# First attention of a four-part transformer kernel: the value and output weights multiplied together once, the weighted sums written as rows of the output

## The chip, the cores and the metric

The kernel runs on one core of a Trainium2 chip. The metric is the time of one execution on the device, in microseconds (us), as the median of several runs. The core has five engines with a queue of instructions each: TensorE (PE; its loads of the stationary operand are shown as PEld), VectorE (DVE), ScalarE (ACT), GpSimd (POOL) and SyncE (SP), which here starts the transfers between memory and the on-chip buffers and closes the program's phases. A queue works strictly in the order in which the program was written, and waits on semaphores for the others.

## The reference

The input x is 8 sequences of 1024 rows with 256 numbers each, all in float32. The result is

```python
x = x + attention_a(layernorm(x))
x = x + ffn(layernorm(x))
x = x + attention_b(layernorm(x))
x = x + ffn(layernorm(x))
```

Only `attention_a` is changed. With 16 heads of 16 numbers, all of which are shared between the heads (there is no private part), it is

```python
share = x @ W_share + b_share                 # queries and keys, the same for every head
v = (x @ Wv + bv) split in 16 heads of 16
att = softmax(causal(share share^T / 4))       # one and the same matrix for all 16 heads
y = att @ v, heads put side by side            # so y = att @ (x @ Wv + bv)
y = y @ Wo + bo
```

Because all heads use the same weights `att`, y is one product of `att` with all 256 columns of v. The rows of `att` sum to 1, so the same result can be written as att @ (x @ (Wv Wo)) + (bv Wo + bo).

## The kernel before

One sequence at a time goes through attention a, the feed-forward part (ffn), attention b and the ffn again. The 1024 rows lie as 8 tiles of 128 rows. The heavy part is attention b, whose 16 heads are done in 4 groups; all else of this sequence and the next is put beside these groups.

The program is a chain of phases, each closed by a barrier: every engine drains, SP clears the semaphores and releases them (L403 and L514 to L519). Phase 0 loads the first weights. The weights phase (phase 1) quantises the ffn weights and does attention a of sequence 0 beside it. Two more phases follow, then the four group phases n = 0 to 3 of each of the 8 sequences (6 of them in a loop), and a last one. `tasks` (L458) says what stands beside a group's attention b. Attention a (`att_a`) stands in group phase n = 1, behind the projection for the next group. It is there 7 times; these 7 phases are called A-phases below, and with the weights phase `att_a` runs 8 times.

Within a phase, each engine's instructions are put in order by hand-written times: every step of `attend` (attention b) and of a side task yields a time, and `side_by_side` (L77) takes the smallest one first. `run_phase` (L470) stretches a side task's times so that it fills the group: the stretch is the length of the group over the sum of the tasks' lengths, at most 1.2. The length 62.0 of att_a is in L448. The times set only the order; what waits for what is set by semaphores.

In `attend`, "E" steps are scores of this group (PE L821 and L822, exponential on ACT L1165), each chunk of four followed by its weighted sums (PE L786) once POOL has masked the diagonal (L654). "X" steps are scores of the next group, needed for their row maxima alone (PE L804 and L807 for the mask, reduced by DVE at L1409). E and X steps share a ring of 3 banks of PSUM, where PE writes its results. The X steps of the next group start after E step 32 and go on to four E steps from the end. "O" steps turn the group's sums round (ACT L1171, PE L830, DVE L1426 and L1429).

`att_a` normalises x (DVE L1320 to L1329, ACT L1177) and then, for 4 pairs of tiles: PE turns the pair round (L841), ACT copies it (L1198), PE makes the shared queries and keys (L871) and the values (L878), ACT and DVE write the former in two halves of precision (L1205, L1444), and DVE writes the values with bv added (L1447). Scores for the maxima (PE L922, L924; DVE L1453) and scores for the exponentials (PE L938, ACT L1215, POOL L669) follow. The last part has 8 rounds, one for each tile of rows `qt`. The weighted sums (PE L895, qt + 1 products of 128x257 in float32, the 257th column being the sum of the weights) go to one of two banks. DVE takes the reciprocal of that column (L1471) and scales the sums (L1474). PE turns the result round (L846), ACT copies it (L1184), PE multiplies it by Wo (L852), and DVE adds it to x (L1482). POOL has added bo to x beforehand (L662). A float32 product shows as two records for each instruction.

## Time and profile before

| | us |
|---|---|
| median of 3 runs | 4474.66 (4474.34 to 4489.24) |
| the profiled execution | 4490.28 |
| its span, first to last instruction | 4488.5 |
| busy: PE | 3523.7 (79%) |
| busy: DVE | 2763.7 (62%) |
| busy: ACT | 1546.1 (34%) |
| busy: POOL | 1745.0 (39%) |
| mean granted TensorE clock, share of full speed | 0.895 |

The profiled execution lies at the upper end of the three runs. An engine's busy time says how long it worked, not whether something waited for it; the barriers between phases mean that time is won or lost phase by phase. The releases of SP (L519) mark the phases' ends: phase 0 ends at 16.9 us and the weights phase at 122.1 us after the span's start. The A-phases in the loop run from 952.5 to 1070.4 us, from 1488.4 to 1606.3, and so on. PEclk is the granted TensorE clock, 1.00 being 2.4 GHz and 0.50 being 1.2 GHz.

### The profile page before, as it was taken

How to read it: one execution, taken by the hardware profiler on the slowest of the kernel's cores; microseconds unless marked ns; L12 is line 12 of the kernel's file. 1: busy time of each engine (PE TensorE's matmuls, PEld its weight loads, DVE VectorE, ACT ScalarE, POOL GpSimd, SP SyncE). 2: the span in 40 equal slices, each digit the busy share in tenths (PEclk: the TensorE clock that was granted, in tenths of full speed). 3: DMA queues.
4: the chain of work that ended last, by engine and by line, in shares of the span. 5: the costliest groups of instructions: out<-in, count | busy, mean ns of one | idle time of the engine just before them, and what ended most of it. 6: DMA issues, size and time to landing. Idle time of an engine off the chain costs nothing.

```text
span 4488.5 us, 58198 instructions
## 1 busy us (share of the span) xinstructions
PE 3523.7 (79%) x20618; PEld 1877.9 (42%) x20618; DVE 2763.7 (62%) x6542; ACT 1546.1 (34%) x3130; POOL 1745.0 (39%) x2542
## 2 busy tenths in 40 slices
PE   5568877888877887788777887778877788778876
PEld 3332534444444444344343443444444344434334
DVE  6735474865839556485656757476573865849437
ACT  2213333333333433243332333433333333324342
POOL 2621153542626335261443514444152532516216
PEclk8778988899988998899888998889988899989988
DMA  1012011121011210202102111112101121020210
GB/s 59 1 47 71 20 24 36 34 64 36 3 43 27 64 36 3 69 1 64 36 3 69 38 29 36 32 38 64 27 13 36 34 64 36 4 67 3 67 26 10
DMA packets 96911, 160.62 MB, mean 36 GB/s; under 512 B 13904, under 2 KB 33232, under 8 KB 95568
## 3 DMA queue, kind: packets, MB, share of 16 engines
q1 hardware_dynamic: 94976, 156.03, 13.7%
q8 instruction: 172, 2.82, 0.3%
q14 instruction: 147, 1.20, 0.1%
q10 hardware_dynamic: 1616, 0.58, 0.1%
HBM read 81.05 MB, written 58.72 MB: 31 GB/s over the span
## 4 chain that ended last, share of the span: by engine, by line
PE 37%; DVE 25%; POOL 14%; issue 11%; ACT 6%; DMA 4%; SPq 1%; POOLq 0%; ACTq 0%; DVEq 0%; another core or an unknown queue 0%
DVE NM L1409 7%; PE PS L1097 5%; POOL HQ L728 4%; PE PS L963 3%; PE PS L786 3%; DMA BIG<-content_parts_d 3%; PE PS L852 2%; PE PS L821 2%; PE PS L1036 2%; PE PS L822 2%; POOL SC L722 2%; ACT XN L1177 2%; DVE ST L1320 2%; PE PS L1102 2%; PE PS L804 2%
## 5 line engine op out<-in xcount | busy, mean ns | idle before, releaser
L1165 ACT ACTIVATE BIG<-PS 128x512 f32<-128x512 f32 (+3 forms) x1536 | 700.6, 488 | 858.2 <-PE PS L822 855.1
L1409 DVE TENSOR_REDUCE NM<-PS 128x1 f32<-128x512 f32 (+3 forms) x1536 | 799.1, 545 | 121.8 <-PE PS L807 105.2
L804 PE MATMUL PS<-BIG 128*128 128x512 f16 (+3 forms) x1536 | 490.2, 351 | 308.9 <-DVE NM L1409 211.5
L821 PE MATMUL PS<-BIG 128*128 128x512 f16 (+3 forms) x1536 | 515.1, 343 | 110.3 <-ACT BIG L1165 49.9
L963 PE MATMUL PS<-WGU_hi,SC 128*128 128x352 f16 x2048 | 485.7, 329 | 64.2 <-DVE SC L1526 47.6
L654 POOL TENSOR_SCALAR_AFFINE_SELECT BIG<-BIG 128x512 f32<-128x512 f32 x256 | 182.3, 712 | 871.5 <-ACT BIG L1165 870.3
L822 PE MATMUL PS<-QX,KX 128*128 128x512 f16 (+3 forms) x1536 | 510.8, 340 | 0.0
L678 POOL TENSOR_TENSOR SC<-SC 128x512 f32<-128x512 f32 x128 | 161.8, 1264 | 838.4 <-DVE SC L1568 838.4
L804 PEld LDWEIGHTS PS<-BIG 128*128 128x128 f16 x1536 | 150.4, 100 | 587.9 <-DVE NM L1409 412.1
L722 POOL TENSOR_TENSOR SC<-SC 128x352 f16<-128x352 f32 x256 | 238.3, 931 | 334.5 <-DVE SC L1358 324.8
L786 PE MATMUL PS<-BIG,VB 128*32 128x512 f32 (+3 forms) x3072 | 351.8, 532 | 18.3 <-POOL BIG L654 17.4
L821 PEld LDWEIGHTS PS<-BIG 128*128 128x128 f16 x1536 | 153.1, 100 | 433.0 <-ACT BIG L1165 189.7
L1249 ACT ACTIVATE SC<-PS 128x768 f16<-128x768 f16 x256 | 207.3, 810 | 330.7 <-PE PS L1018 329.7
L963 PEld LDWEIGHTS PS<-WGU_hi,SC 128*128 128x128 f16 x2048 | 193.2, 102 | 231.8 <-issue 87.3
L1036 PE MATMUL PS<-WD_hi,SC 128*128 128x256 f16 x1536 | 252.0, 285 | 32.8 <-ACT SC L1249 32.8
L963 PE MATMUL PS<-WGU_lo,SC 128*128 128x352 f16 x1024 | 252.4, 330 | 0.0
L1243 ACT ACTIVATE SC<-PS 128x352 f32<-128x352 f32 x256 | 118.3, 462 | 339.4 <-PE PS L963 338.8
L807 PE MATMUL PS<-TRI,IDB 128*128 128x128 bf16 x1024 | 233.3, 231 | 0.0
L1566 DVE TENSOR_TENSOR SC<-PS,COS 128x512 f32<-128x512 f32 x128 | 88.0, 688 | 221.7 <-PE PS L1091 163.4
L728 POOL TENSOR_TENSOR HQ<-SC,BMH 128x352 f16<-128x352 f16 x256 | 208.7, 815 | 0.0
L728 POOL TENSOR_TENSOR HQ<-SC,BMHT 128x352 f16<-128x352 f16 x256 | 199.3, 779 | 20.1
L822 PEld LDWEIGHTS PS<-QX,KX 128*128 128x128 f16 x1536 | 155.9, 102 | 85.8 <-issue 44.0
(189 smaller groups left out, 6480.2 us busy)
## 6 DMA issues: line engine op xcount, KB each, us to landing
BIG<-rope_parts_d SPq DMA_DIRECT2D x192, 256.0 KB, 3.9
rope_parts_d<-SC SPq DMA_DIRECT2D x128, 256.0 KB, 2.4
BIG<-content_parts_d SPq DMA_DIRECT2D x128, 128.0 KB, 5.5
XU<-n_L_attn_a_hidden_states SPq DMA_DIRECT2D x8, 1024.0 KB, 5.9
content_parts_d<-SC SPq DMA_DIRECT2D x64, 128.0 KB, 2.6
XV<-XU SPq DMA_DIRECT2D x8, 1024.0 KB, 4.6
out_y<-XV SPq DMA_DIRECT2D x8, 1024.0 KB, 5.0
content_parts_d<-CLQ SPq DMA_DIRECT2D x32, 128.0 KB, 2.6
```

What stands on the lines that cost most here:

```text
L722: po.tensor_tensor(HV, H1, H2, ALU.subtract).then_inc(h_rounded, 1)
L728: po.tensor_tensor(blocks(HQ[:, i % 2, j, 0:HH]), blocks(HV), spread(scale, HH // BLK), ALU.mult).then_inc(hq_parts, 1)
L786: last = mm(PS[32 * s:32 * s + 32, 3 + c, q0 - 512 * c:512], VB[:, g % 2, kt, s, :], PT[:, n % 2, s, 0:q1 - q0], start=(kt == 0), stop=(kt ...
L804: last = mm(o[:, 0:w], q[:, s, qt * P:(qt + 1) * P], kk[:, s, k0:k1], start=True, stop=not diagonal)
L807: last = mm(o[:, w - P:w], IDB[:, :], TRI[:, :], start=False, stop=True)
L821: mm(o[:, 0:q1 - q0], kk[:, s, kt * P:(kt + 1) * P], q[:, s, q0:q1], start=True, stop=False)
L822: mm(o[:, 0:q1 - q0], KX[:, s, kt * P:(kt + 1) * P], QX[:, q0:q1], start=False, stop=True).then_inc(e_psum, 1)
L963: last = mm(o[:, 0:HH], XQP[:, xh, at:at + P], WGU[wh][:, k, n0:n0 + HH], start=(n_mm == 0), stop=(n_mm == 5))
L1036: last = mm(o[:, 0:C], HQT[:, half, hh * 384 + j * P:hh * 384 + (j + 1) * P], WD[wh][:, 3 * half + j, :], start=(n_mm == 0), stop=(n_mm == ...
L1097: last = mm(o, w[:, k, g, :], XTB[:, k, cols], start=(k == 0), stop=(k == KC - 1))
L1165: ac.activation(PT[:, n % 2, s, 0:q1 - q0], ring(u, kind)[:, 0:q1 - q0], ACT.Exp, scale=SCALE_B).then_inc(e_done, 1)
L1409: ve.tensor_reduce(out, o[:, 0:k1 - k0], AX.X, ALU.max, negate=True).then_inc(m_done, 1)
```

## The change

Wv and Wo are multiplied once, in the weights phase (`fold`): PE turns the four 128x128 blocks of Wv and two blocks of the broadcast bv round, ACT copies them, PE makes Wv Wo and bv Wo, ACT overwrites WV with the product, and DVE adds bv Wo to BO. WO is therefore loaded in phase 0, on ACT's queue, and no longer by SP afterwards. From then on the values are x @ (Wv Wo): they have no bias, and ACT writes them (in `shared`) where DVE did. Weighted sums of such values are rows of the output already: each round is now the products, the reciprocal, and one DVE instruction that scales the sums and adds them to x. The turning round, the copy and the product by Wo are gone from all 8 rounds. The rounds stand 1.3 apart in the hand-written times where they stood 2 apart, and the length of att_a is 54.0. (Line numbers in the diff's new lines are those of the changed kernel.)

```diff
@@ -23,7 +23,7 @@
 HCH = ((0, 128), (128, 128), (256, 96))
-FIRST_LOADS, LATER_LOADS = 19, 13
+FIRST_LOADS, LATER_LOADS = 20, 12
 KPN = "(k p) n -> p k n"
@@ -247,7 +247,7 @@
         VA = SC[:, 1536:1536 + NT * 257].rearrange("p (t n) -> p t n", t=NT)
-        YA = SC[:, 3592:3848]
+        WVT, BVT = SC[:, 4224:4736], SC[:, 4736:4992]
         XNF = XN[:, :, :].rearrange("p t n -> p (t n)")
@@ -445,7 +447,7 @@
 
-        OUT_B, LATENTS, ATT_A = ("out_b", (), 10.5), ("latents", (), 24.0), ("att_a", (), 62.0)
+        OUT_B, LATENTS, ATT_A = ("out_b", (), 10.5), ("latents", (), 24.0), ("att_a", (), 54.0)
         XU_PARTS, XV_PARTS = [(tuple(range(n)), tuple(range(n, NT))) for n in (XU_FIRST, XV_FIRST)]
@@ -582,7 +584,7 @@
             close(0)
-            for dst, src in ((WO, wo), (WKV, wkv), (WQ, wq), (WOB, wob)):
+            for dst, src in ((WKV, wkv), (WQ, wq), (WOB, wob)):
                 load(dst[:, :, :], src.rearrange(KPN, p=P))
@@ -658,6 +660,8 @@
                 pool.wait_ge(xn_ready, NT)
+                if not before:
+                    pool.wait_ge(bias_ready, 1)
                 po.memset(VA[:, :, C:C + 1], 1.0).then_inc(ones_ready, 1)
@@ -854,6 +858,25 @@
             def att_a(t0, kf, before):
+                def fold():
+                    for mb in range(KC):
+                        for ib in range(KC):
+                            at = (KC * mb + ib) * P
+                            tr(PS[:, 2, at:at + P], WV[:, ib, mb * P:(mb + 1) * P], IDF[:, :])
+                    for mb in range(KC):
+                        last = tr(PS[:, 3, mb * P:(mb + 1) * P], BV[:, mb * P:(mb + 1) * P], IDF[:, :])
+                    last.then_inc(fold_psum, 1)
+                    pe.wait_ge(fold_ready, 2)
+                    for ib in range(KC):
+                        for mb in range(KC):
+                            at = (KC * mb + ib) * P
+                            mm(PS[:, 4, ib * C:(ib + 1) * C], WVT[:, at:at + P], WO[:, mb, :],
+                               start=(mb == 0), stop=(mb == KC - 1))
+                    for mb in range(KC):
+                        last = mm(PS[:, 3, 256:512], BVT[:, mb * P:(mb + 1) * P], WO[:, mb, :],
+                                  start=(mb == 0), stop=(mb == KC - 1))
+                    last.then_inc(fold_psum, 1)
+
                 def transposes():
@@ -873,6 +896,8 @@
                             pe.wait_ge(va_ready, p)
+                        elif not before:
+                            pe.wait_ge(fold_ready, 3)
                         for j in range(2):
@@ -881,14 +906,14 @@
                     for qt in range(NT):
-                        yield t0 + (42 + 2 * qt) * kf
+                        yield t0 + (42 + 1.3 * qt) * kf
                         o = PS[:, 5 + qt % 2, :]
                         if qt == 0:
                             pe.wait_ge(ae_done, NCH)
                             pe.wait_ge(acausal_done, NT)
                             pe.wait_ge(ones_ready, 1)
                         if qt >= 2:
-                            pe.wait_ge(ya_ready, qt - 1)
+                            pe.wait_ge(o_added, qt - 1)
                         for kt in range(qt + 1):
@@ -896,18 +921,9 @@
 
-                def outputs():
-                    for qt in range(NT):
-                        yield t0 + (44.4 + 2 * qt) * kf
-                        pe.wait_ge(ya_ready, qt + 1)
-                        if qt >= 1:
-                            pe.wait_ge(o_added, qt)
-                        if qt == 0 and not before:
-                            pe.wait_ge(loaded, 16 * LATER_LOADS)
-                        out_rows(qt, YA, WO, B7)
-                        yield t0 + (45.2 + 2 * qt) * kf
-                        out_product(qt, WO, B7)
-
+                if not before:
+                    yield t0
+                    fold()
                 yield from side_by_side(transposes(), products())
@@ -937,7 +953,7 @@
                        start=True, stop=True).then_inc(ae_psum, 1)
-                yield from side_by_side(values(), outputs())
+                yield from values()
 
@@ -1142,6 +1158,7 @@
                 load(WV[:, :, :], wv.rearrange(KPN, p=P))
+                load(WO[:, :, :], wo.rearrange(KPN, p=P))
                 load(BV[:, :], bv.rearrange("(a n) -> a n", a=1).broadcast_to([P, C]))
@@ -1184,6 +1201,14 @@
             def att_a(t0, k, before):
+                if not before:
+                    yield t0
+                    act.wait_ge(fold_psum, 1)
+                    ac.activation(WVT, PS[:, 2, :], ACT.Copy).then_inc(fold_ready, 1)
+                    ac.activation(BVT, PS[:, 3, 0:256], ACT.Copy).then_inc(fold_ready, 1)
+                    act.wait_ge(fold_psum, 2)
+                    ac.activation(WV[:, :, :], PS[:, 4, :].rearrange("p (k n) -> p k n", k=KC),
+                                  ACT.Copy).then_inc(fold_ready, 1)
                 yield t0 + 4.5 * k
@@ -1204,6 +1229,9 @@
                                           bias=bias[:, 0:1]).then_inc(sh_ready, 1)
+                        act.wait_ge(va_psum, p + 1)
+                        ac.activation(VA[:, 2 * p:2 * p + 2, 0:C], B6.rearrange("p (t n) -> p t n", t=2),
+                                      ACT.Copy).then_inc(va_ready, 1)
 
@@ -1213,9 +1241,6 @@
                     ac.activation(pa(n), PS[:, 5 + n % 2, 0:q1 - q0], ACT.Exp, scale=SCALE_A).then_inc(ae_done, 1)
-                for qt in range(NT):
-                    yield t0 + (44.6 + 2 * qt) * k
-                    copy_yt(qt, B7)
 
@@ -1435,6 +1460,9 @@
                 yield from moments(XU, t0, 4 * k)
+                if not before:
+                    dve.wait_ge(fold_psum, 2)
+                    ve.tensor_tensor(BO[:, :], BO[:, :], PS[:, 3, 256:512], ALU.add).then_inc(bias_ready, 1)
                 for p in range(4):
@@ -1443,9 +1471,6 @@
                                                 ALU.add, ALU.subtract).then_inc(shlo_ready, 1)
-                    dve.wait_ge(va_psum, p + 1)
-                    ve.tensor_tensor(VA[:, 2 * p:2 * p + 2, 0:C], B6.rearrange("p (t n) -> p t n", t=2),
-                                     BV[:, :].unsqueeze(1).broadcast_to([P, 2, C]), ALU.add).then_inc(va_ready, 1)
                 for i, (qt, c) in enumerate(M_CHUNKS):
@@ -1463,25 +1488,15 @@
 
-                def normalised():
-                    for qt in range(NT):
-                        yield t0 + (43.3 + 2 * qt) * k
-                        o = PS[:, 5 + qt % 2, :]
-                        dve.wait_ge(apv_psum, qt + 1)
-                        step(ve.reciprocal(RDA[:, qt:qt + 1], o[:, C:C + 1]))
-                        if qt >= 1:
-                            dve.wait_ge(yt_psum, qt)
-                        ve.tensor_scalar(YA, o[:, 0:C], RDA[:, qt:qt + 1], None, ALU.mult).then_inc(ya_ready, 1)
-
-                def added():
-                    for qt in range(NT):
-                        yield t0 + (46 + 2 * qt) * k
-                        dve.wait_ge(o_psum, qt + 1)
-                        if qt == 0:
-                            dve.wait_ge(bias_added, 1)
-                        ve.tensor_tensor(XU[:, qt, :], XU[:, qt, :], B7[:, 256:512], ALU.add).then_inc(o_added, 1)
-
-                yield from side_by_side(normalised(), added())
+                for qt in range(NT):
+                    yield t0 + (43.3 + 1.3 * qt) * k
+                    o = PS[:, 5 + qt % 2, :]
+                    dve.wait_ge(apv_psum, qt + 1)
+                    step(ve.reciprocal(RDA[:, qt:qt + 1], o[:, C:C + 1]))
+                    if qt == 0:
+                        dve.wait_ge(bias_added, 1)
+                    ve.scalar_tensor_tensor(XU[:, qt, :], o[:, 0:C], RDA[:, qt:qt + 1], XU[:, qt, :],
+                                            ALU.mult, ALU.add).then_inc(o_added, 1)
 
```

The stretch of the A-phases goes from 1.192 to its cap of 1.2. The order of instructions changes at two places that matter below. The first is PE's queue at the end of an A-phase, from the next-to-last round on. Before:

```order
L895 MATMUL PS<-SC 128x257 x5
L804 MATMUL PS<-BIG 128x512
L807 MATMUL PS<-TRI,IDB 128x128
L846 MATMUL PS<-IDF,SC 128x128 x2
L821 MATMUL PS<-BIG 128x128
L822 MATMUL PS<-QX,KX 128x128
L852 MATMUL PS<-WO,XT 128x256 x2
L821 MATMUL PS<-BIG 128x128
L822 MATMUL PS<-QX,KX 128x128
L895 MATMUL PS<-SC,XN 128x257 x2
L895 MATMUL PS<-SC 128x257 x6
L846 MATMUL PS<-IDF,SC 128x128 x2
```

and now, where L920 is the weighted sum, L808 and L811 the X step, L825 and L826 the E step, and L790 attention b's own weighted sum:

```order
L920 MATMUL PS<-SC,XN 128x257 x2
L920 MATMUL PS<-SC 128x257 x6
L808 MATMUL PS<-BIG 128x512
L808 MATMUL PS<-BIG 128x384
L811 MATMUL PS<-TRI,IDB 128x128
L808 MATMUL PS<-BIG 128x512 x2
L811 MATMUL PS<-TRI,IDB 128x128
L825 MATMUL PS<-BIG 128x128
L826 MATMUL PS<-QX,KX 128x128
L825 MATMUL PS<-BIG 128x128
L826 MATMUL PS<-QX,KX 128x128
```

Before, the last X step stood ahead of the last weighted sum, and two of the last four E steps did too. Now four X steps and all four E steps stand behind it. DVE's queue has the same shift at its end; there L1495 is the reciprocal, L1498 the scaling with the addition, and L1434 the X step's maximum:

```order
L1495 RECIPROCAL RDA<-PS 128x1
L1498 SCALAR_TENSOR_TENSOR XU<-PS,RDA,XU 128x256
L1434 TENSOR_REDUCE NM<-PS 128x1 x4
L1451 RECIPROCAL RD<-PS 128x16
L1454 TENSOR_TENSOR AO<-PS,RD 128x4x64
```

Before, no maximum stood behind the last scaling. The second place is ACT's queue where the values are made. Before, with L1205 the two halves of the shared rows, L1165 the exponentials of E steps and L1198 the copy of a turned pair:

```order
L1205 ACTIVATE SC<-PS,BSA 128x256
L1205 ACTIVATE SC<-PS,BSH 128x256
L1165 ACTIVATE BIG<-PS 128x512 x2
L1205 ACTIVATE SC<-PS,BSA 128x256
L1205 ACTIVATE SC<-PS,BSH 128x256
L1165 ACTIVATE BIG<-PS 128x512 x6
```

and now, with L1233 the copy of the values:

```order
L1230 ACTIVATE SC<-PS,BSA 128x256
L1230 ACTIVATE SC<-PS,BSH 128x256
L1233 ACTIVATE SC<-PS 128x2x256
L1182 ACTIVATE BIG<-PS 128x512 x2
L1230 ACTIVATE SC<-PS,BSA 128x256
L1230 ACTIVATE SC<-PS,BSH 128x256
L1233 ACTIVATE SC<-PS 128x2x256
L1182 ACTIVATE BIG<-PS 128x512 x5
```

The copy of the values stands ahead of the exponentials of the two E steps that PE does behind the value product.

## Rows read from the trace of the kernel before

**Rows 1.** The page's shares of the chain of work that ended last, whole program.

```profile
PE 37%; DVE 25%; POOL 14%; issue 11%; ACT 6%; DMA 4%; SPq 1%; POOLq 0%; ACTq 0%; DVEq 0%; another core or an unknown queue 0%
```

**Rows 2.** Windows, an A-phase: us, busy PE, PEld, DVE, ACT, POOL, then PEclk.

```profile
1488.41:1606.30 117.89, 102.88 (x546) 57.33 (x546) 61.07 (x145) 44.34 (x99) 21.53 (x26) 0.99 0.22 61
```

**Rows 3.** PE's timeline, end of that phase; columns: start us, length us, what, [idle].

```profile
1567.93 0.67 PE L895 MATMUL PS<-SC,XN 128*128 128x257 f32 x2 [0.20 <-issue]
...
1596.11 2.77 PE L895 MATMUL PS<-SC 128*128 128x257 f32 x12
1598.72 0.38 PE L846 MATMUL PS<-IDF,SC 128*128 128x128 f32 x2
1598.94 0.22 PE L821 MATMUL PS<-BIG 128*128 128x128 f16 x1
...
1599.57 1.13 PE L852 MATMUL PS<-WO,XT 128*128 128x256 f32 x4 [0.36 <-ACT XT L1184]
1600.54 0.22 PE L821 MATMUL PS<-BIG 128*128 128x128 f16 x1
1600.60 0.22 PE L822 MATMUL PS<-QX,KX 128*128 128x128 f16 x1
...
1601.89 0.43 PE L786 MATMUL PS<-BIG,VB 128*32 128x128 f32 x8
1603.12 0.63 PE L830 MATMUL PS<-IDF,BIG 128*128 128x128 f32 x4 [0.81 <-ACT BIG L1171]
```

**Rows 4.** Windows over the two parts of that stretch.

```profile
1567.90:1598.90 31.00, 29.44 (x154) 22.22 (x155) 15.32 (x38) 3.93 (x12) 0.64 (x1) 1.00 0.00 1
1598.90:1606.30 7.40, 4.85 (x40) 3.08 (x38) 2.86 (x8) 2.30 (x6) 0.64 (x1) 1.00 0.00 0
```

**Rows 5.** Groups by form; columns as shapes xcount | busy us, mean ns.

```profile
L1409 DVE TENSOR_REDUCE NM<-PS 128x1 f32<-128x512 f32 x768 | 515.1, 679 | 34.8 <-PE PS L807 18.6 <-PE PS L804 14.7
L1474 DVE TENSOR_SCALAR SC<-PS,RDA 128x256 f32<-128x256 f32 x64 | 31.0, 484 | 10.7 <-PE PS L846 7.5
L1501 DVE SCALAR_TENSOR_TENSOR XU<-PS,XU 128x256 f32<-128x256 f32 x64 | 26.7, 417 | 69.8 <-PE PS L1036 69.8
L1447 DVE TENSOR_TENSOR SC<-PS,BV 128x512 f32<-128x512 f32 x32 | 22.2, 692 | 2.5 <-PE PS L878 1.5
L1198 ACT ACTIVATE XT<-PS 128x512 f32<-128x512 f32 x32 | 18.9, 590 | 15.8 <-PE PS L841 15.1
```

**Rows 6.** Timelines of ACT and POOL, end of the same phase.

```profile
1600.85 0.28 ACT L1165 ACTIVATE BIG<-PS 128x128 f32<-128x128 f32 x1 [1.16 <-PE PS L822]
1601.20 0.64 POOL L654 TENSOR_SCALAR_AFFINE_SELECT BIG<-BIG 128x512 f32<-128x512 f32 x1 [15.82 <-ACT BIG L1165]
```

**Rows 7.** ACT's timeline beside the last value product of the phase.

```profile
1542.20 1.09 ACT L1165 ACTIVATE BIG<-PS 128x512 f32<-128x512 f32 x2 [1.32 <-PE PS L822]
```

**Rows 8.** Timelines of PE and DVE, weights phase.

```profile
31.74 1.11 PE L841 MATMUL PS<-IDF,XN 128*128 128x128 f32 x4 [31.74 <-ACT XN L1177]
85.27 0.67 PE L895 MATMUL PS<-SC,XN 128*128 128x257 f32 x2 [0.55 <-POOL SC L669]
113.92 0.41 DVE L1371 TENSOR_SCALAR WKX<-WKR 128x512 f32<-128x512 f32 x1
114.99 2.48 DVE L1374 CAST KX<-SEL 32x1024 f16<-32x1024 f32 x4
121.19 0.42 DVE L1482 TENSOR_TENSOR XU<-XU,PS 128x256 f32<-128x256 f32 x1 [3.39 <-PE PS L852]
122.18 2.71 DVE L1320 BATCH_NORM_STATS2 ST<-XU 128x6 f32<-128x256 f32 x8 [0.56 <-SPq L519]
```

**Rows 9.** SyncE's own waits; columns: who, for what, us in total, times, longest.

```profile
SPq L516 <- DMA DELTA<-in_delta: 6.2, 1, 6.2
```

**Rows 10.** Windows over group phases 2 and 3 of two iterations.

```profile
2142.11:2381.57 239.46, 186.21 (x1106) 94.16 (x1106) 135.35 (x336) 90.16 (x179) 105.15 (x152) 0.88 0.14 34
2678.13:2920.97 242.84, 189.04 (x1106) 95.98 (x1106) 135.27 (x336) 90.23 (x179) 104.67 (x152) 0.88 0.14 33
```

More of the change, by code:

```diff
@@ L337, in build @@
         apv_psum = psem("apv_psum")
-        ya_ready = psem("ya_ready")
+        fold_psum = psem("fold_psum")
+        fold_ready = psem("fold_ready")
+        bias_ready = psem("bias_ready")
         yt_psum = psem("yt_psum")
```

## The prediction

> **What bounds the kernel now.** I read the page's chain first: PE has 37% of it and DVE 25% [rows 1], so neither engine alone is the bound, and each phase has to be looked at by itself. Then the window over an A-phase of the loop: it takes 117.9 us, with PE busy for 102.9, DVE for 61.1 and ACT for 44.3, at full clock almost throughout (0.99) [rows 2]. PE is the one to relieve here. The barrier at the end of each phase hands whatever a phase gains straight to the total.
>
> Then PE's timeline at the end of the phase [rows 3]. The reader is to see that the eight rounds begin at 1567.93, that the last weighted sum ends at 1598.85 or so (PE turns its result round from 1598.72, while the sum drains), and that the phase is over at 1606.30. In the first part, 31.0 us, PE is busy for 29.44 and DVE for 15.3, at full clock; in the second, 7.4 us, PE works for 4.85 only, and waits for short steps of others [rows 4]. So the first part shrinks with PE's work, the second only with a chain of waits.
>
> **What the change takes from PE in an A-phase.** A round's turning takes 0.22 us from start to start (1598.72 to 1598.94), its product by Wo 0.97 (1599.57 to 1600.54) [rows 3], together 1.19. By the order printed above, six of the eight rounds have theirs ahead of the last weighted sum, so 6 x 1.19 = 7.1 us go from the first part. PE's idle time there is 31.0 - 29.44 = 1.56 us [rows 4], nearly all of it ahead of a product, until ACT has made its copy, as the 0.36 in the row at 1599.57 [rows 3]; I take it as gone. Four X steps (two of them with a mask) and two E steps move behind the last sum; each half of an E step of 128 columns takes 0.06 from start to start (1600.54 to 1600.60) [rows 3], so an E step 0.12 and an X step of 512 columns, one product of four times that length, 0.24, together 1.2 us. The first part becomes 30.9 - 7.1 - 1.5 - 1.2 = 21.1 us.
>
> **What stands at the end instead.** This is the step that speaks against the change. In the new order DVE has one reciprocal, one scaling and then four maxima behind the last sum. The first two take 0.7 us until the next instruction can start: the reciprocal with its wait some 0.3, and the scaling with addition between 417 ns, the form with x in place of a scalar column, and 484 ns, the form with the column of reciprocals [rows 5]; I take 0.45. A maximum over 512 columns takes 679 ns, 0.6 from start to start [rows 5], and the four, one of them shorter, end at 3.1 us. The ring has three banks, so the third E step waits for the fourth maximum; its exponential starts at 3.6. From the last exponential (1600.85) through POOL's mask (1601.20), attention b's last sums (1601.89), ACT's copies and the turning (1603.12) to 1606.30 the phase now takes 5.4 us [rows 3, 6]; without the seventh and eighth products among these steps it is 4.5. The second part is thus 8.1 us against 7.4 before: longer, though PE has less to do. Add 0.5 us for small stalls of the same kind ahead (a weighted sum has two banks, and round qt waits for the addition of round qt - 2, which DVE makes 0.7 us after that sum, or later if maxima stand before it; the sum between takes 0.9 us and more). The saving is 30.9 + 7.4 - 21.1 - 8.1 - 0.5 = 8.6 us in each A-phase, 60 us in seven. Bounds: 10.5 if the closing stall hides, 6.5 if each round also waits.
>
> **The values on ACT.** DVE's 692 ns become a copy of the same size on ACT, 590 ns as the copy of a turned pair [rows 5]. It is queued ahead of the exponentials of two E steps, and PE makes these two behind the same product. Today ACT begins the exponentials at 1542.20, 1.32 us after it got idle [rows 7]; the copy's data arrive before theirs, so it fills that gap and pushes them by 0.1 us or so. PE then waits for them only if it has filled the ring of three. I take 0, with 0 to 0.3 for each of four pairs as bounds (inside the 6.5 above); below nothing it can hardly go, as DVE is idle for long there. ACT's eight copies and DVE's eight separate additions go too; neither engine is the bound in the last part [rows 4], so nothing more is booked. The maxima of attention a, where DVE does bound, are unchanged.
>
> **The weights phase.** The fold is 6 transposes, 3 copies and 6 products. PE's first instruction today is at 31.74, having waited for ACT and that for DVE's moments [rows 8], and the phase begins at 16.9; the cover is whole. Without it the fold would cost some 6 us once (six products of 0.43, three copies of 0.6, the transposes and the waits between). DVE gets one addition more (417 ns for that size) and loses four of 692 ns [rows 5]; but the second pair's shared rows come to DVE only when PE and ACT have made them, so I take these as filling gaps. I take a gain of 0.2, between -0.5 and 2. At its end the rounds start at 85.27, and DVE begins the rotated weights at 113.92, after the last scaling [rows 8]. The same 7.1 us and the waits (2.0, as the copy is less hidden here) go. The last two weight tiles, now behind the last sum, add 0.5. So DVE begins them at 113.92 - 7.1 - 2.0 + 0.5 = 105.3. They take 3.55 us, to 117.47, and the phase closes 0.57 after its last instruction (121.61 to 122.18) [rows 8]. Today the last round is caught behind them: its product and addition end at 121.61. Afterwards nothing is. The end is 105.3 + 3.55 + 0.57 = 109.4 in place of 122.2: 12.8, and 13.0 with the 0.2; 11 to 15 as bounds.
>
> **Phase 0.** SP waits 6.2 us for the last of ACT's loads [rows 9], and Wo's 256 KB are put ahead of it: one issue more, some 0.5 us, and data more. I take 0.7 (0 to 1.5).
>
> **Sum.** 60.2 + 13.0 - 0.7 = 72.5 us. The profiled execution goes from 4490.3 to 4417.8. It lies 15.6 us above the median of the runs; the part that changes is the same in all the loop's A-phases, so I subtract the same from the median: 4474.7 - 72.5 = 4402 us.
>
> **Rivals.**
>
> *More is gained (4385).* The closing stall hides behind attention b's sums, or the maxima go faster: each A-phase gains 2.5 us more, 17 in all. For it: PE is idle for 2.55 of the last 7.4 us already [rows 4]. Against it: the third E step needs a maximum that is fourth in DVE's queue.
>
> *The two banks bound the rounds (4423).* With the product gone, less PE work stands between two sums. If six rounds each wait 0.5 us for the addition before, behind up to three maxima, it costs 3 us a phase, 21 in all. For it: a maximum is as long as PE's work between two early sums. Against it: from round 3 on a sum alone takes 1.7 us and more, and DVE is busy half of the time [rows 4].
>
> *The clock takes part of it back (4426).* The same two phases, with the same work, took 239.46 us in one iteration and 242.84 in another [rows 10]: 3.4 us hang on where the low clock falls, and an A-phase of another length moves that for all that follow. In the other form, PE is now idle for long behind the last sum, the clock falls to 1.2 GHz there, and the 3.4 us of work left to PE take twice as long. Either costs 7 x 3.4 = 24 us. The last 7.4 us show no drop today, at 1.00, with 2.55 us of idle time in them [rows 4]. The Trainium skill (TensorE: Matmul & The Clock Gate, "What's actually happening") has the throttled clock as the default, which activity lifts; by it the emptier end of the phase is the likelier place for a drop, and the result 4426 rather than 4402.
>
> *Slower (4521).* The half clock takes hold from the first rounds on, as PE's queue is thinned by the missing products. The sums' 15.6 us (36 of 0.43) and what is between them would then take 17 us more, which is 8.4 us more than the phase saves: 59 us in seven, less the 12 of the other phases. It decides from 8.6 us of such a stretch's loss on. Against it: PE was busy for 29.44 of 31.0 at full clock [rows 4], and what remains between the sums is as dense.
>
> **How the numbers follow.** Chances: forecast 0.50, more 0.15, banks 0.15, clock 0.15, slower 0.05. The range of 4378 to 4432 takes in the bounds of an A-phase (6.5 to 10.5, so -15 and +13 about the sum), those of the weights phase (2 either way) and both middle rivals with 6 us around them. A measurement of this kernel can tell 0.5%, 22 us, from no change. The forecast and "more" are faster by over that, and so are the two middle rivals except where they come together with a bad end of the others, for which I keep 0.05. Faster 0.91, same 0.05, slower 0.04 (a fifth of the last rival stays inside the 0.5%).
>
> **What would show it.** In the changed profile an A-phase in the loop should take 109.3 us, with PE busy for about 92. From the first to the end of the last weighted sum it should be 21 to 22 us, and from there to the barrier about 8, with four maxima of DVE in a row and PE waiting for them. The scaling with addition should take 420 to 490 ns, and the copy of values 590 on ACT. The weights phase should end about 12 us earlier, its last work being the casts of L1374. If the two clearly differ, the bank rival shows as PE idle ahead of the weighted sums until DVE's addition, and the clock rival as a PEclk below 0.95 in the A-phase or group phases 2 and 3 longer than 240 us. The prediction is wrong if an A-phase saves under 6.5 us.

## The result, and the profile after

The changed kernel took 4458.2 us (median of 7 runs, 4441.7 to 4460.7), the kernel before 4483.9 (7 runs beside them, 4474.3 to 4490.4). The ratio is 0.9938, with a 95% interval of 0.9923 to 0.9954. By the ratio that is 28 us less, 21 to 35, and 26 between the medians. It is faster, by 0.6%, but by well under half of the 72.5 us that were forecast, and 4458 lies outside the range of 4378 to 4432. The profiled execution went from 4490.3 to 4454.3 us.

The page of the changed kernel, span, busy times and the shares of the chain of waits:

```profile
span 4452.6 us, 57182 instructions
PE 3466.9 (78%) x20252; PEld 1831.7 (41%) x20252; DVE 2714.4 (61%) x6447; ACT 1536.3 (35%) x3101; POOL 1744.2 (39%) x2542
...
PE 38%; DVE 25%; POOL 14%; issue 10%; ACT 6%; DMA 4%; SPq 1%; POOLq 0%; ACTq 0%; DVEq 0%; another core or an unknown queue 0%
```

PE has lost 57 us of work, DVE 49, and the chain's shares are within a point of those in [rows 1]. The work is gone; most of the time isn't. Measured from barrier to barrier, the 36 us that the two profiles differ by lie as follows: 14.0 in the weights phase (105.2 to 91.2), 19.5 in the seven A-phases, 2.5 in all other phases together. So the shortfall is in the A-phases: 19.5 in place of 60.2.

Windows over the same A-phase as in [rows 2], its eight rounds and its closing part as in [rows 4]; columns: us, busy PE, PEld, DVE, ACT, POOL, PEclk:

```profile
1470.75:1585.40 114.65, 95.00 (x498) 50.18 (x498) 54.72 (x133) 42.94 (x95) 21.43 (x26) 0.96 0.22 62
1555.92:1576.20 20.28, 20.28 (x107) 15.55 (x108) 10.39 (x28) 1.44 (x4) 0.63 (x1) 1.00 0.00 1
1576.20:1585.40 9.20, 5.21 (x38) 2.69 (x36) 4.27 (x10) 2.09 (x6) 0.64 (x1) 0.73 0.00 0
```

An A-phase is best cut in three: the front, from the barrier to the first weighted sum; the rounds, to the end of the last sum; and the closing part. Before they took 79.5, 30.9 and 7.4 us. Now they take 85.2, 20.3 and 9.2. The rounds have PE busy without a gap and are even shorter than forecast. The front, in which the change seemed to touch nothing that counts, is 5.6 us longer.

PE's timeline in that front, at the first pairs of tiles (L845 turns a pair, L894 makes the shared rows, L903 the values, L825 and L826 are an E step):

```profile
1509.93 0.63 PE L845 MATMUL PS<-IDF,XN 128*128 128x128 f32 x4 [0.55 <-ACT XT L1223]
1510.40 1.03 PE L894 MATMUL PS<-XT,WSH 128*128 128x256 f32 x4
1511.26 1.89 PE L903 MATMUL PS<-WV,XT 128*128 128x256 f32 x8
1512.99 0.22 PE L825 MATMUL PS<-BIG 128*128 128x128 f16 x1
1513.05 0.22 PE L826 MATMUL PS<-QX,KX 128*128 128x128 f16 x1
...
1513.21 0.60 PE L845 MATMUL PS<-IDF,XN 128*128 128x128 f32 x4
1515.48 1.10 PE L894 MATMUL PS<-XT,WSH 128*128 128x256 f32 x4 [1.66 <-ACT XT L1223]
...
1520.63 1.10 PE L894 MATMUL PS<-XT,WSH 128*128 128x256 f32 x4 [0.52 <-DVE SC L1472]
...
1526.42 1.10 PE L894 MATMUL PS<-XT,WSH 128*128 128x256 f32 x4 [2.10 <-DVE SC L1472]
```

Three times PE waits ahead of the shared product, 4.3 us in all. (Behind the last pair it waits another 1.1 us ahead of the first scores for attention a's maxima, L938, for the same low halves. With length 62, in the first experiment below, neither wait is there.) What it waits for is named: ACT's copy of the turned pair (L1223) and DVE's low halves (L1472), which come after ACT's shared rows (L1230). ACT's timeline beside it says why they are late:

```profile
1510.64 0.59 ACT L1223 ACTIVATE XT<-PS 128x512 f32<-128x512 f32 x1
1513.30 0.28 ACT L1182 ACTIVATE BIG<-PS 128x128 f32<-128x128 f32 x1 [2.07 <-PE PS L826]
1513.48 0.47 ACT L1230 ACTIVATE SC<-PS,BSA 128x256 f16<-128x256 f32 x1
1513.83 0.48 ACT L1230 ACTIVATE SC<-PS,BSH 128x256 f16<-128x256 f32 x1
1514.19 0.61 ACT L1233 ACTIVATE SC<-PS 128x512 f32<-128x512 f32 x1
...
1514.82 0.63 ACT L1223 ACTIVATE XT<-PS 128x512 f32<-128x512 f32 x1
```

PE had the shared product ready by about 1511.4. ACT could have copied it then; it had been idle since 1511.2. But the next instruction in its queue is an exponential (L1182), and PE makes that one's scores at 1512.99, behind the value product of 1.7 us. ACT stands still for 2.07 us, and the shared rows, DVE's halves, the next pair's copy and PE's next shared product all slide back. In the kernel before the shared rows stand first:

```profile
1528.93 0.47 ACT L1205 ACTIVATE SC<-PS,BSA 128x256 f16<-128x256 f32 x1 [0.24 <-PE PS L871]
1529.31 0.47 ACT L1205 ACTIVATE SC<-PS,BSH 128x256 f16<-128x256 f32 x1
1530.77 0.45 ACT L1165 ACTIVATE BIG<-PS 128x128 f32<-128x128 f32 x2 [1.00 <-PE PS L822]
```

The cause of the new order would be the number in `("att_a", (), 62.0)`, which became 54.0. It raised the stretch of all of the side task's times from 1.192 to 1.2. ACT's shared rows of pair p stand at t0 + (8.2 + 2p) k, where t0 is 14.5 times the stretch and k 0.75 times. For the first pair that goes from 24.61 to 24.78, and an exponential of ACT stands at 24.70; at the other three pairs one is passed in the same way. PE's order of the same steps stays, so the two engines no longer agree on the order. It also means that the sentence ahead of the prediction, by which the copy of the values stands ahead of the exponentials of both E steps, holds for the second one only: the first stands ahead of the shared rows. The experiments test this.

### The profile page after: what moved, and what is told of

It reads as the page before. It is cut to its first block, busy times and chain, and to the rows that moved or that the text cites. A ratio compares the mean times of both kernels' runs of the same rounds, so it can differ in the third digit from the quotient of the medians.

```text
span 4452.6 us, 57182 instructions
## 1 busy us (share of the span) xinstructions
PE 3466.9 (78%) x20252; PEld 1831.7 (41%) x20252; DVE 2714.4 (61%) x6447; ACT 1536.3 (35%) x3101; POOL 1744.2 (39%) x2542
## 4 chain that ended last, share of the span: by engine, by line
PE 38%; DVE 25%; POOL 14%; issue 10%; ACT 6%; DMA 4%; SPq 1%; POOLq 0%; ACTq 0%; DVEq 0%; another core or an unknown queue 0%
DVE NM L1434 7%; PE PS L1113 5%; POOL HQ L732 4%; PE PS L979 3%; PE PS L790 3%; DMA BIG<-content_parts_d 3%; PE PS L825 2%; PE PS L1052 2%; PE PS L920 2%; PE PS L826 2%; POOL SC L726 2%; DVE ST L1345 2%; PE PS L1118 2%; ACT XN L1194 2%; PE PS L808 2%
## 5 line engine op out<-in xcount | busy, mean ns | idle before, releaser
L1182 ACT ACTIVATE BIG<-PS 128x512 f32<-128x512 f32 (+3 forms) x1536 | 702.6, 489 | 1046.6 <-PE PS L826 1043.9
L1434 DVE TENSOR_REDUCE NM<-PS 128x1 f32<-128x512 f32 (+3 forms) x1536 | 798.4, 545 | 129.8 <-PE PS L811 97.0
L808 PE MATMUL PS<-BIG 128*128 128x512 f16 (+3 forms) x1536 | 486.4, 352 | 311.5 <-DVE NM L1434 220.2
L825 PE MATMUL PS<-BIG 128*128 128x512 f16 (+3 forms) x1536 | 513.3, 342 | 116.5 <-ACT BIG L1182 49.8
L826 PE MATMUL PS<-QX,KX 128*128 128x512 f16 (+3 forms) x1536 | 508.9, 339 | 0.0
L808 PEld LDWEIGHTS PS<-BIG 128*128 128x128 f16 x1536 | 150.5, 100 | 594.0 <-DVE NM L1434 420.7
L790 PE MATMUL PS<-BIG,VB 128*32 128x512 f32 (+3 forms) x3072 | 353.8, 535 | 21.3 <-POOL BIG L656 21.3
L825 PEld LDWEIGHTS PS<-BIG 128*128 128x128 f16 x1536 | 152.7, 100 | 444.1 <-ACT BIG L1182 192.4
L811 PE MATMUL PS<-TRI,IDB 128*128 128x128 bf16 x1024 | 233.4, 231 | 0.0
L826 PEld LDWEIGHTS PS<-QX,KX 128*128 128x128 f16 x1536 | 155.8, 101 | 83.1 <-issue 42.7
```

The lines of the kernel that those rows point to most:

```text
L790: last = mm(PS[32 * s:32 * s + 32, 3 + c, q0 - 512 * c:512], VB[:, g % 2, kt, s, :], PT[:, n % 2, s, 0:q1 - q0], start=(kt == 0), stop=(kt ...
L808: last = mm(o[:, 0:w], q[:, s, qt * P:(qt + 1) * P], kk[:, s, k0:k1], start=True, stop=not diagonal)
L811: last = mm(o[:, w - P:w], IDB[:, :], TRI[:, :], start=False, stop=True)
L825: mm(o[:, 0:q1 - q0], kk[:, s, kt * P:(kt + 1) * P], q[:, s, q0:q1], start=True, stop=False)
L826: mm(o[:, 0:q1 - q0], KX[:, s, kt * P:(kt + 1) * P], QX[:, q0:q1], start=False, stop=True).then_inc(e_psum, 1)
L1182: ac.activation(PT[:, n % 2, s, 0:q1 - q0], ring(u, kind)[:, 0:q1 - q0], ACT.Exp, scale=SCALE_B).then_inc(e_done, 1)
```

## The experiments

The span of an A-phase and its parts are those of one that recurs in the loop. The first of the seven is longer in every kernel and is left out. The granted clock of the front was 0.98 where no other is given. Ratios are to the kernel before, run on the same chip in the same batch.

**The length back at 62.**

```diff
-        OUT_B, LATENTS, ATT_A = ("out_b", (), 10.5), ("latents", (), 24.0), ("att_a", (), 54.0)
+        OUT_B, LATENTS, ATT_A = ("out_b", (), 10.5), ("latents", (), 24.0), ("att_a", (), 62.0)
```

> The changed kernel with the length of att_a put back to 62.0, so that the stretch of an A-phase is again 1.192 and not 1.2; the rounds still stand 1.3 apart. In ACT's queue the first E step's exponential stands behind the shared rows again, as before the change. Theory A (the 5.7 us that the changed kernel loses ahead of the first round in each A-phase come from that exponential, which the stretch put ahead of the shared rows): the first round begins about 79.5 us after the phase's start in place of 85.2, an A-phase takes about 109 us in place of 114.6, the whole kernel 7 x 5.7 = 40 us less than the changed one, some 4418. Theory B (they come from the copy of the values on ACT, which holds up what is queued behind it): the copy is still on ACT, so the A-phase stays at 114.6 us and the kernel at 4458.

Measured: 4413.1 us, ratio 0.985 (0.9824 to 0.9876). One number of the change, put back, gives 45 us more than the change itself between the medians, and some 39 by the two ratios. Windows of the A-phase, the rounds and the closing part:

```profile
1449.08:1556.69 107.61, 92.96 (x498) 49.54 (x498) 54.92 (x133) 43.49 (x95) 21.59 (x26) 0.98 0.25 67
1528.61:1547.67 19.06, 19.06 (x98) 15.29 (x98) 10.40 (x28) 0.98 (x3) 0.00 (x0) 1.00 0.00 1
1547.67:1556.69 9.02, 5.27 (x48) 2.18 (x46) 4.27 (x10) 2.47 (x7) 1.27 (x2) 1.00 0.00 0
```

The front is 79.5 us again, as before the change. The A-phase is 1.4 us shorter than the 109 expected, nearly all of it in the rounds.

**Only ACT's shared rows earlier, the length left at 54.**

```diff
-                        yield t0 + (8.2 + 2 * p) * k
+                        yield t0 + (8.0 + 2 * p) * k
```

> The changed kernel, stretch 1.2 and all, with only ACT's time for the shared rows and the copy of the values set from 8.2 to 8.0 of att_a's own units, which puts them ahead of that exponential again. Theory A: the same as with the length of 62.0, A-phase about 109 us, kernel some 4418. Theory B: 114.6 us and 4458. If length 62.0 helps and this does not, something else in the stretch did it.

Measured: 4417.9 us, ratio 0.9858 (0.9834 to 0.9883); an A-phase 108.3 to 109.1 us, its front 78.9 to 80.0 (the longer ones at a clock of 0.96). In the traces the orders of PE, DVE and POOL are the changed kernel's to the last row; only ACT's differs. At a clock of 0.98 the front goes from 85.2 to 78.9 us by that: the late shared rows cost 6.3 us here, and the 5.6 against the kernel before is less only because the stretch of 1.2 makes the front 0.6 us shorter otherwise. What the length of 62 has beyond this kernel is 1.2 us in the rounds (20.3 against 19.1), where the stretch places X and E steps otherwise.

**The values copied by DVE again, the length left at 54.**

```diff
-                        act.wait_ge(va_psum, p + 1)
-                        ac.activation(VA[:, 2 * p:2 * p + 2, 0:C], B6.rearrange("p (t n) -> p t n", t=2),
-                                      ACT.Copy).then_inc(va_ready, 1)
...
+                    dve.wait_ge(va_psum, p + 1)
+                    ve.tensor_copy(VA[:, 2 * p:2 * p + 2, 0:C],
+                                   B6.rearrange("p (t n) -> p t n", t=2)).then_inc(va_ready, 1)
```

> The changed kernel with the copy of the values taken from ACT and given to DVE, where the addition of bv used to be; stretch 1.2, the exponential still ahead of the shared rows. Theory A: the A-phase stays near 114.6 us (within 1.5) and the kernel near 4458. Theory B: the first round comes 5.7 us earlier, A-phase about 109 us, kernel some 4418.

Measured: 4481.3 us, ratio 0.9991 (0.9975 to 1.0007); an A-phase mostly 116.3, its front 87.0 at a clock of 0.96. So the copy on ACT is not what costs. At the same clock of 0.98 in the front, one A-phase took 115.5 us here and 114.6 in the changed kernel, so with the late shared rows the copy on ACT is even worth 0.8 us. That is what PE waits longer ahead of the first scores for the maxima (L938, 1.9 in place of 1.1 us). The kernel as a whole missed the expected 4458 by 23 us. Of the 34 us between the two profiles 11 lie in the A-phases; the rest lies in other phases, such as group phases of 118 in place of 114.6 us, and was not followed.

**The kernel before with the length at 60**, so that its stretch reaches the cap too.

```diff
-        OUT_B, LATENTS, ATT_A = ("out_b", (), 10.5), ("latents", (), 24.0), ("att_a", (), 62.0)
+        OUT_B, LATENTS, ATT_A = ("out_b", (), 10.5), ("latents", (), 24.0), ("att_a", (), 60.0)
```

> The kernel before with nothing changed but the length of att_a, 60.0 in place of 62.0, which takes the stretch of the A-phases to 1.2 as well. Theory A: the kernel before loses the same time from this number alone: A-phase about 117.9 + 5 = 123 us, kernel some 4520, slower by 0.8%. Theory B: no change, 117.9 us and 4484.

Measured: 4555.5 us, ratio 1.0167 (1.0142 to 1.0193). The number alone, with no other part of the change, makes the kernel before 70 us slower. Its A-phase, and ACT's timeline at the first pair:

```profile
1503.12:1628.31 125.19, 104.97 (x546) 58.06 (x546) 60.88 (x145) 43.69 (x99) 21.48 (x26) 0.97 0.20 57
```

```profile
1546.62 0.28 ACT L1165 ACTIVATE BIG<-PS 128x128 f32<-128x128 f32 x1 [2.59 <-PE PS L822]
1546.79 0.47 ACT L1205 ACTIVATE SC<-PS,BSA 128x256 f16<-128x256 f32 x1
1547.15 0.48 ACT L1205 ACTIVATE SC<-PS,BSH 128x256 f16<-128x256 f32 x1
```

The same picture, without a copy of values on ACT: the exponential first, after an idle 2.59 us, then the shared rows. The front takes 87.0 us in place of 79.5, and the rounds and the closing part are unchanged (30.9, 7.4). Most of these fronts had a clock of 0.96. The one at 0.98 took 86.0 us, so at the same clock the price is 6.5 us, where 5 were expected. The seven A-phases together account for 54 of the 66 us between the two profiles. The other 12 lie in phases in which the order did not change, several of them 3 us longer (118 in place of 114.6).

**ACT's order alone.** The kernel with length 62 with only this:

```diff
-                        yield t0 + (8.2 + 2 * p) * k
+                        yield t0 + (8.35 + 2 * p) * k
```

PE's, DVE's and POOL's orders are the same as with length 62, to the last row. In ACT's queue with length 62, at the first pair, two exponentials (L1182) stand together behind the shared rows and values. Here (+ marks where the two stand now) one has gone ahead:

```
+L1182 ACTIVATE BIG<-PS 128x128
 L1230 ACTIVATE SC<-PS,BSA 128x256
 L1230 ACTIVATE SC<-PS,BSH 128x256
 L1233 ACTIVATE SC<-PS 128x2x256
+L1182 ACTIVATE BIG<-PS 128x128
 L1223 ACTIVATE XT<-PS 128x512
```

> The kernel with length 62, with the keys of ACT's shared rows at 8.35 instead of 8.2. PE's and DVE's orders and all lengths stay as with length 62; in ACT's queue alone each pair's shared rows (and values) come one exponential later, as in the changed kernel. Theory (that place in ACT's queue costs the 5.6 us, since ACT then waits for a product that PE makes behind the value products): the first sum of attention a starts 85.2 us into an A-phase instead of 79.5, an A-phase takes 113.3 us and the kernel 4413 + 40 = 4453 us (ratio 0.993). Rival (the other keys that the stretch of 1.2 shifts, those of the X steps and maxima, carry the larger part): the A-phase stays at 107.6 to 110 us, the kernel 4413 to 4430.

Measured: 4446.6 us, ratio 0.9917 (0.989 to 0.9944); an A-phase 114.3 us, its front 86.2, its rounds and closing part those of length 62 to 0.01 us. This and the run with 8.0 are the cleanest of the runs: one engine's instructions moved by one place, and it costs 6.7 us an A-phase, a little more than the 5.6 expected. Of the 6.7 us PE is idle for 4.3 ahead of the shared products and 1.7 ahead of the first scores for the maxima; 0.8 more are PE's busy time. Groups of this A-phase by form (busy, mean ns, idle before and its releasers):

```profile
L894 PE MATMUL PS<-XT,WSH 128*128 128x256 f32 x16 | 4.3, 393 | 4.3 <-DVE SC L1472 2.6 <-ACT XT L1223 1.7
```

and with length 62:

```profile
L894 PE MATMUL PS<-XT,WSH 128*128 128x256 f32 x16 | 4.1, 380 | 0.0
```

The row of this kernel stands in the changed kernel word for word too. In the kernel before with length 60, and with the values on DVE, the same 4.3 us are there, all behind DVE. In no kernel that has the shared rows first is there any in such an A-phase.

**The values on DVE, the length at 62**, the other half of that comparison.

> The kernel with length 62, but the values are copied to SBUF by DVE and not by ACT. Here no exponential of an E step stands ahead of the shared rows' copies. Theory (the place of the copy costs nothing by itself once the order of ACT's queue is as before, as the prediction had it): an A-phase within 0.7 us of the 107.6 with ACT's copy, the kernel 4408 to 4418 us (ratio 0.984 to 0.986). Rival (DVE's own queue is the longer way, as in the run with the crossing, where the A-phase took 1.7 us more with the copy on DVE): 109.3 us, 4425. Second rival (ACT's copy is what costs, and the crossing only made it worse): 106 us, 4402.

Measured: 4404.5 us, ratio 0.9828 (0.9797 to 0.9859); an A-phase 107.6 us, with the front 79.5, the rounds 19.1 and the closing part 9.0, all as with the copy on ACT. Where the shared rows come first, it makes no difference to the A-phase which engine copies the values.

**The spacing of the rounds.** The change also puts the sums 1.3 apart in place of 2. With the length at 62, 1.75 and 2.0 were tried in both places:

```diff
-                        yield t0 + (42 + 1.3 * qt) * kf
+                        yield t0 + (42 + 2 * qt) * kf
...
-                    yield t0 + (43.3 + 1.3 * qt) * k
+                    yield t0 + (43.3 + 2 * qt) * k
```

> The kernel with length 62 and the changed one's weighted sums, but the sums' keys (PE) and the scalings' keys (DVE) stand 1.75 apart instead of 1.3, so that the work of the other stages is spread over more of the rounds and DVE's maxima stand ahead of the last scaling. Theory (the closing part is set by DVE's maxima queued behind the last scaling): the closing part falls from 9.0 to about 7.3 us, of which the rounds give back up to 0.5 by the E and X steps that move into them; an A-phase 106.0 to 106.6 us against 107.6 with length 62 alone, the kernel about 4403 us (ratio 0.982 to the kernel before). Rival (the chain exponential, mask, last sums of the other attention sets the closing part, or the clock falls there anyway): 107.6 us, no difference beyond 4 us, 4413. Third: the rounds lengthen by more than the closing part shortens, 109 us, 4423.

> The kernel with length 62, with the sums and scalings 2.0 apart, as the sums stood before the change, in place of 1.3. It shows what the closer spacing is worth by itself. Theory (the spacing alone decides how much of the other stages' work stands behind the last sum): all maxima and the last E steps stand ahead of it, so the closing part is about 6.5 to 7 us as in the kernel before less the products, and the rounds about 1.5 us longer than the 19.1 with 1.3: an A-phase of 105.5 to 107, the kernel 4398 to 4410. Rival (the sums then wait for keys of the other stages that stand between them and come late): the A-phase 109 us or more, 4423 and above.

Measured: with 1.75 4397.6 us, ratio 0.9796 (0.9775 to 0.9817), an A-phase 106.4, or 107.7 where the clock of its front was 0.96; with 2.0 4394.3 us, ratio 0.9789 (0.977 to 0.9809), an A-phase 106.5 in most. Windows with 2.0, the rounds and the closing part:

```profile
1524.31:1546.20 21.89, 21.66 (x119) 16.36 (x120) 12.75 (x32) 1.81 (x6) 0.64 (x1) 1.00 0.00 1
1546.20:1551.29 5.09, 2.34 (x29) 1.21 (x25) 1.93 (x6) 1.53 (x4) 0.64 (x1) 0.96 0.01 3
```

The closing part falls by 3.9 us, where 2 to 2.5 were expected, and the rounds grow by 2.8, where 1.5 were. With 1.75 it is 5.6 us, where 7.3 were expected, and the rounds are 21.2, 2.2 longer, where up to 0.5 were expected; the net gain at the same clock is as forecast in both. With 2.0 DVE has no maximum left in the closing part, and PE's remaining work is 2.3 us in place of 5.3; that work stands in the rounds. Of the net gain of 1.1 us, 0.8 is idle time of PE in the two parts. The seven A-phases make 9 us of difference in the profiles; the medians, from different chips, differ by 19. These are the fastest kernels of the study: the one with 2.0 took 94 us less than the kernel before beside it, and 64 less than the changed kernel in its own runs.

**Length 65, spacing 2.0**, to see whether any length will do that keeps the shared rows first.

> Length 65 in place of 62 with the spacing 2.0, so a stretch of 1.137 in place of 1.192 and a new interleaving of the two attentions. Theory (any length whose stretch keeps the shared rows ahead of the exponential is about as good, the A-phase being bound by PE's 92 us of work and a few chains): 106.5 us give or take 1, the kernel 4387 to 4402 us (ratio 0.979 give or take 0.0017). Rival (the interleaving is so sensitive that a new number costs as 60 or 54 did): 110 us or more, 4420 and above.

Measured: 4418.7 us, ratio 0.9842 (0.9819 to 0.9866); an A-phase 111.4 us, 4.9 more than with 62 (2.0 in the front, 0.8 in the rounds, 2.1 in the closing part). The theory, that any length does which keeps the shared rows first, is wrong: PE has no idle time ahead of the shared products here, and yet the A-phase is past the 110 us of the rival (the kernel, at 4418.7, just short of its 4420). The stretch is 1.149 (72.7, the length of the group, over 14.5 + 0.75 x 65), and not the 1.137 of the expectation. It puts other steps elsewhere. Half of the 4.9 us is PE's busy time (95.0 in place of 92.6, at a clock of 0.95 in place of 0.98) and half is idle time; which steps cost it was not followed.

## Why the prediction was wrong

**Bound and phases: right.** PE with chains of waits in the A-phases, and the gain of a phase handed to the total; all others together moved by 2.5 us.

**The weights phase: right.** Forecast 13.0 less; measured 14.0, and the fold is hidden in it, as forecast: PE turns the blocks round from 17.45, makes the products from 19.95 to about 24.7 us, and then waits until 32.20 for ACT anyway. DVE's timeline at the phase's end, against [rows 8]:

```profile
102.41 0.48 DVE L1498 SCALAR_TENSOR_TENSOR XU<-PS,RDA,XU 128x256 f32<-128x256 f32 x1
...
104.56 0.41 DVE L1396 TENSOR_SCALAR WKX<-WKR 128x512 f32<-128x512 f32 x1
...
105.63 2.48 DVE L1399 CAST KX<-SEL 32x1024 f16<-32x1024 f32 x4
108.68 1.41 DVE L1345 BATCH_NORM_STATS2 ST<-XU 128x6 f32<-128x256 f32 x4 [0.57 <-SPq L521]
```

The rotated weights begin at 104.6 (forecast 105.3), and the casts are the last work. Phase 0 became 0.5 us longer, forecast 0.7, but it took 16.8 to 17.8 us in kernels with the same loads, and 15.7 and 16.9 in the two without, so one pair of profiles does not show that size.

**The rounds: right, and a little too careful.** Forecast 21.1 us and 0.5 of stalls; measured 20.3 with no idle time at all. The bank rival didn't happen. PE's busy time in the whole A-phase, forecast as about 92, is 95.0, and 93.0 with length 62.

**The closing part: the mechanism right, the size 1.1 us too small, mostly by the clock.** Forecast 8.1, measured 9.2. DVE's and PE's timelines behind the last sum in the changed kernel:

```profile
1576.42 0.48 DVE L1498 SCALAR_TENSOR_TENSOR XU<-PS,RDA,XU 128x256 f32<-128x256 f32 x1
1576.82 2.34 DVE L1434 TENSOR_REDUCE NM<-PS 128x1 f32<-128x512 f32 x4
```

```profile
1577.56 0.39 PE L808 MATMUL PS<-BIG 128*128 128x512 f16 x1 [0.73 <-DVE NM L1434]
...
1580.74 0.65 PE L790 MATMUL PS<-BIG,VB 128*32 128x128 f32 x8 [0.56 <-POOL BIG L656]
1582.20 1.94 PE L834 MATMUL PS<-IDF,BIG 128*128 128x128 f32 x8 [0.81 <-ACT BIG L1188]
```

The scaling took 484 ns (the upper of the two values named), and the four maxima end 3.0 us after the last sum, forecast 3.1. The turning at the end (L834) took 1.94 us at a granted clock of 0.50, after PE had been idle for 0.56 and 0.81 us in the steps before it. In the same execution, two of the seven A-phases had no drop in this part. One of them:

```profile
2109.96:2118.24 8.28, 4.17 (x38) 1.91 (x36) 4.18 (x10) 2.08 (x6) 0.63 (x1) 1.00 0.00 0
```

It took 8.3 us, and its turning 1.12. So the drop costs 0.9 us, and the steps were mis-sized by 0.2: the third E step's exponential starts at 3.4 us and not at 3.6, and from there to the barrier it is 4.9 us and not 4.5. That is the form of the clock rival in which the clock falls behind the last sum, at 0.9 us and not the 3.4 that were allowed for it. The rule of the Trainium skill that was cited with that rival (TensorE: Matmul & The Clock Gate, "What's actually happening": the throttled clock is the default and activity lifts it) makes the emptier end the likelier place for a drop. The traces agree in the main: none of the seven closing parts showed one before, at 2.55 us of idle time, and five of seven do now, at 4.0. But two with the same order and 4.1 us of idle time do not, and with length 62 only one of seven does, at 3.8 us in most, so idle time alone does not decide it here.

**The step that failed: "The values on ACT ... I take 0", with "0 to 0.3 for each of four pairs".** The four pairs cost 5.6 us more together; seven times that is 39 us, nearly the whole of the 40.7 us by which the A-phases fell short; the rounds' surplus of 1.3 and the closing part's lack of 1.1 nearly cancel, and one A-phase of the seven took 117.6 us at a clock of 0.94. The step took the copy to stand ahead of the exponentials of both E steps behind the value product; ACT's queue had one of the two ahead of the shared rows. The step asked what one new copy does in that queue, found a gap for it, and was right on that: with the length at 62 it costs nothing (the runs with ACT's and with DVE's copy both take 107.6). What it didn't ask was what else moved in that queue. That the stretch went from 1.192 to 1.2 was noted ahead of the prediction, and ACT's rows printed there ended in L1165 x6 before and in L1182 x5 behind the same two copies now: one exponential had gone ahead of the shared rows. The sum had no term for the stretch, and so none for the wait of those rows for a value product of 1.7 us. None of the rivals led there either. An A-phase saved 3.2 us. The rivals with a saving under the bound of 6.5 us (5.6 with the two banks, 5.2 with the clock) had their loss in the rounds, the closing part or the clock, and none in the front.

Had the number stayed at 62, an A-phase would have saved 10.3 us in place of the forecast's 8.6, and the kernel 72 us between medians, against the 72.5 of the sum (by the interval of the ratio 56 to 79). That this sum fits does not make the prediction of the actual change right, and the fit itself is partly luck: between the two profiled executions the difference is 87 us, of which the A-phases make 70 (forecast 60.2) and the weights phase 15 (forecast 13.0).

The Trainium skill (PSUM — Partial Sum Buffer, "Engine vs sequencer instructions") says that the queues of ScalarE, VectorE and GpSimd are strictly first in, first out. The trace agrees: ACT's 2.07 us of idle time while its shared rows' data lay ready is exactly that. Put against the two printed orders, this rule leads to the missing term: ahead of a pair's shared rows stands an exponential, so they wait for the product before it on PE, 1.7 us, and then PE's next pair waits for them.

## What to carry to other kernels

Where times by hand or a planner's costs set the order, treat a change of such a number as an edit of its own, on every engine: compare each queue row by row around the steps that two engines hand to each other, and ask of each in-order queue whether a step with its data ready now stands behind one whose data come later on the producer's queue. Numbers that seem to differ by nothing (1.192 and 1.2) can swap two such steps: here that cost 5.6 us of the 10.3 that an A-phase gains with the length of 62, and in the kernel before it cost 70 us with no other change. And when a change carries both a real saving and a new schedule, measure the old schedule with the new work as well: here it was worth 45 us more, and 64 with the old spacing. The run with length 65 shows the limit of the lesson: the right order at this one place is needed, but it does not make every schedule good.

## What was not expected of the hardware

- The scaling with addition, with a column in place of a constant, took 484 ns for 256 columns, the same as the scaling alone in [rows 5], and not the 417 of the addition in [rows 5], which reads two tensors and no column. So the longer time goes with the column here, not with the second tensor; it was not measured by itself.
- The granted clock falls to 0.50 in some places and not in others that look alike (the two closing parts above). The same A-phase, with the same orders, took 114.6 us at a clock of 0.96 and 117.6 at 0.94 in one execution. In the changed kernel the group phase after the A-phase that ends at 2118.25 took 118.2 us in place of the 114.6 of its like, at a clock of 0.85 in place of 0.87. Such moves, of 3 to 4 us, are as large as the 3.2 us that an A-phase gained. Phases are best compared at the same clock.
